# Four graph layers on eight cores: one second-norm root for the last four graphs, products of ones at the start, and a new order

**Profiler page.** The page is one execution under the profiler, slowest core; times in us unless marked ns, Lnnn a source line. Parts: engine busy times, 40 slices in busy tenths (PEclk is TensorE's granted clock), DMA queues, the critical chain, the costliest instruction groups (busy, mean ns, idle before and its releaser), DMA issues. The chain is left out here.

```text
span 144.1 us, 2705 instructions; the slowest of 8 cores (141.5 to 144.1 us)
## 1 busy us (share of the span) xinstructions
PE 124.3 (86%) x809; PEld 109.9 (76%) x809; DVE 92.7 (64%) x331; ACT 81.5 (57%) x191; POOL 80.9 (56%) x149
## 2 busy tenths in 40 slices
PE   0496859989999999999999998999999999987520
PEld 0284438568989988999998897999789999976310
DVE  2223685799875908659685479673569736588473
ACT  3335721399893499940669861658972078365330
POOL 8260068405999988438674178669050895470612
PEclk9999999999999999999999999999999999998555
DMA  2899996000000000000000000000100001001002
GB/s 52 182 266 319 329 351 250 5 0 0 7 2 0 0 5 0 0 7 0 0 0 0 0 5 0 0 0 9 73 0 0 0 0 45 34 0 48 27 0 73
DMA packets 2466, 7.52 MB, mean 52 GB/s; under 512 B 530, under 2 KB 915, under 8 KB 1939
## 3 DMA queue, kind: packets, MB, share of 16 engines
q1 hardware_dynamic: 2304, 7.34, 16.1%
q10 hardware_dynamic: 148, 0.02, 0.1%
HBM read 6.31 MB, written 1.05 MB: 51 GB/s over the span
## 5 line engine op out<-in xcount | busy, mean ns | idle before, releaser
L1227 POOL TENSOR_TENSOR rstd<-var,half 128x4 f32<-128x4 f32 (+1 forms) x20 | 19.0, 953 | 21.8 <-DVE var L911 21.5
L407 PE MATMUL ps_n<-h_hi,w_hi 128*128 128x256 f32 x72 | 21.4, 298 | 0.2
L409 PE MATMUL ps_n<-h_hi,w_lo 128*128 128x256 f32 x72 | 20.5, 285 | 0.0
L408 PE MATMUL ps_n<-h_lo,w_hi 128*128 128x256 f32 x72 | 20.5, 285 | 0.0
L820 ACT ACTIVATE x<-res,shift,rstd 128x128 f32<-128x128 f32 x36 | 14.7, 488 | 1.8 <-POOL shift L1238 1.8
L407 PEld LDWEIGHTS ps_n<-h_hi,w_hi 128*128 128x128 f32 x72 | 13.6, 189 | 0.7 <-issue 0.5
L408 PEld LDWEIGHTS ps_n<-h_lo,w_hi 128*128 128x128 f32 x72 | 13.6, 189 | 0.1
L409 PEld LDWEIGHTS ps_n<-h_hi,w_lo 128*128 128x128 f32 x72 | 13.6, 189 | 0.0
L895 DVE BATCH_NORM_STATS2 stats<-res 128x6 f32<-128x128 f32 x48 | 10.8, 282 | 1.8 <-POOL res L1311 1.4
L1274 POOL TENSOR_TENSOR s_sq<-right 128x12 f32<-128x12 f32 x4 | 2.0, 493 | 15.8 <-DVE right L1014 15.8
L407 PE MATMUL ps_r<-h_hi,w_hi 128*128 128x264 f32 x32 | 9.5, 296 | 0.0
(11 more groups left out here) (279 smaller groups left out, 401.5 us busy)
## 6 DMA issues: line engine op xcount, KB each, us to landing
inputs<-in_inputs SPq DMA_DIRECT2D x3, 1024.0 KB, 15.7
staging<-in_conv SPq DMA_DIRECT2D x1, 1152.0 KB, 12.5
out<-x SPq DMA_DIRECT2D x3, 256.0 KB, 2.0
staging<-in_gates SPq DMA_DIRECT2D x1, 576.0 KB, 14.0
inputs<-in_inputs SPq DMA_DIRECT2D x1, 512.0 KB, 5.9
inputs<-in_inputs SPq DMA_DIRECT2D x2, 256.0 KB, 9.7
matrices<-in_matrices SPq DMA_DIRECT2D x1, 256.0 KB, 10.0
out<-x SPq DMA_DIRECT2D x2, 128.0 KB, 1.7
```

Source lines behind the costliest of these rows:

```text
L407: pe.matmul(ps, wh, hi, start=start, stop=False)
L408: pe.matmul(ps, wh, lo, start=False, stop=False)
L409: return pe.matmul(ps, wl, hi, start=False, stop=stop)
L1227: pool.tensor_tensor(rstd[i][:, c], var[i][:, c], half[:, 0:b - a], ALU.pow).then_inc(s_rstd[i], 1)
```

**Starting point.**

- time of the kernel, median of 3 runs: 145.53 us (145.41 to 145.92)
- profiled execution, its time: 145.96 us
- profiled execution, span of the slowest core (0): 144.1 us
- spans of the other seven cores: 141.5 to 143.6 us
- TensorE busy on core 0: 124.3 us (86%)
- VectorE, ScalarE, GpSimd busy: 92.7, 81.5, 80.9 us

**Computes.**

```python
x = _layernorm(x + _L0_gnn_ref(x, nodemask, adj, L0_gnn_W))          # masked attention, scores times adj
x = _layernorm(x + _L1_gnn_ref(x, adj, L1_gnn_weight, L1_gnn_bias))  # adj @ (x @ weight) + bias
x = _layernorm(x + _L2_gnn_ref(x, adj, ...))                         # 17-tap convolution, message passing, GRU gates
x = _layernorm(x + _L3_gnn_ref(x, adj, L3_gnn_W, L3_gnn_b))          # relu(norm_adj @ (x @ W.T + b))

def _layernorm(x, axis=-1, eps=1e-05):
    m = jnp.mean(x, axis=axis, keepdims=True)
    v = jnp.var(x, axis=axis, keepdims=True)
    return (x - m) / jnp.sqrt(v + eps)
```

**Modification.** Norm 2 of graphs 12 to 15 gets one variance step, one root and one scale step over four columns instead of two of each over two columns (`mid` in place of `back` in what they wait for). VectorE fills a tile with ones first (`fill_ones`), and TensorE multiplies it with itself (`spin`), 256 columns at a time, into a bank that nothing reads: 22 products ahead of the first mask spread, 2 behind it and 8 behind the second. The third mask bank is `ps_3` instead of `ps_n`. All four compute engines get new lists of steps; the start and the end of the lists are shown.

```diff
--- before.py
+++ after.py
@@ -163,6 +163,7 @@
         conv = sb("conv", [W])
         conv_hi = sb("conv_hi", [W], F32R)
         conv_lo = sb("conv_lo", [W], F32R)
+        ones = conv_lo[:, 0:3 * P]
         gr = sb("gr", [W])
         gz = sb("gz", [W])
         gh = sb("gh", [W])
@@ -220,7 +221,7 @@
 
         def mask_bank(g):
 
-            return (ps_2, ps_h, ps_n, ps_z)[g]
+            return (ps_2, ps_h, ps_3, ps_z)[g]
 
         def earlier(bank_of, pieces, a):
 
@@ -232,6 +233,7 @@
         s_first_scores, s_first_x, s_first_adjt = sem("s_first_scores"), sem("s_first_x"), sem("s_first_adjt")
         s_first = {XT: s_first_scores, ADJ: s_first_scores, X: s_first_x, ADJT: s_first_adjt}
         s_mask_in, s_rows_in, s_w_se = sem("s_mask_in"), sem("s_rows_in"), sem("s_w_se")
+        s_ones_in = sem("s_ones_in")
         s_one_row, s_mask_bits, s_maskps, s_rowsps = sem("s_one_row"), sem("s_mask_bits"), sem("s_maskps"), sem("s_rowsps")
         s_wsum, s_whi, s_wlo = sem("s_wsum"), sem("s_whi"), sem("s_wlo")
         s_wlo_pool = sem("s_wlo_pool")
@@ -288,7 +290,11 @@
 
         def pieces_to(i, q):
 
-            return front(q) if i < 2 else back(q)
+            return front(q) if i < 2 else mid(q) if i == 2 else back(q)
+
+        def looks_to(i, q):
+
+            return back(q) if i == 2 else pieces_to(i, q)
 
         def by_vector(i, a):
 
@@ -296,6 +302,8 @@
 
         def shifts_to(i, q):
 
+            if i == 2:
+                return mid(q)
             pieces = FRONT if i < 2 else BACK
             return sum(a < q and not by_vector(i, a) for a, _ in pieces)
 
@@ -408,6 +416,12 @@
                 pe.matmul(ps, wh, lo, start=False, stop=False)
                 return pe.matmul(ps, wl, hi, start=False, stop=stop)
 
+            def spin(n):
+
+                pe.wait_ge(s_ones_in, 1)
+                for _ in range(n):
+                    pe.matmul(ps_n[:, 0:2 * P], ones[:, 0:P], ones[:, P:3 * P], start=True, stop=True)
+
             def spread_mask(g):
 
                 if g == 0:
@@ -478,6 +492,7 @@
 
                 pe.wait_ge(s_matrices, 16)
                 pe.wait_ge(s_centre, 1)
+                pe.wait_ge(s_mask, GROUPS)
                 pe.matmul(ps_3[:, 0:P], centre[:, :], w3, start=True, stop=True).then_inc(s_w3ps, 1)
 
             def turn_x2(g):
@@ -652,24 +667,25 @@
                 pe.matmul(col(out_bank(a), a), part(ADJT, a, b), col(bias3_d, a), start=True, stop=False)
 
 
-            spread_mask(0); spread_mask(1); spread_mask(2); interp(0, 2); interp(2, 4); scores(0, 2); scores(2, 4)
-            turn_prob(0, 2); spread_mask(3); attend(0, 2); turn_prob(2, 4); attend(2, 4); spread_rows(); aggregate(0, 2)
-            aggregate(2, 4); weigh1(0, 2); weigh1(2, 4); interp(4, 8); centred_weights(); scores(4, 8); turn_x2(0)
-            interp(8, 12); conv1(0); scores(8, 12); turn_prob(4, 8); message(0); attend(4, 8); taps(0, 0, 4)
-            taps(0, 4, 6); turn_prob(8, 12); turn_v(0); taps(0, 6, 10); attend(8, 12); distance(0); taps(0, 10, 16)
...
-            gates_conv(12, 14); gates_nmp(14, 16); gates_conv(14, 16); aggregate_bias(14, 15); weigh3(12, 14)
-            turn_y(12, 14); turn_y(14, 16); weigh3(14, 16); aggregate_bias(15, 16); aggregate3(12, 14)
-            aggregate3(14, 15); aggregate3(15, 16)
+            spin(12); spin(2); spin(2); spin(2); spin(2); spin(2); spread_mask(0); spin(2); spread_mask(1); spin(2)
+            spin(1); spin(1); spin(1); spin(1); spin(1); spin(1); interp(0, 2); interp(2, 4); scores(0, 2); scores(2, 4)
+            spread_rows(); turn_prob(0, 2); attend(0, 2); turn_prob(2, 4); attend(2, 4); spread_mask(2); spread_mask(3)
+            aggregate(0, 2); aggregate(2, 4); weigh1(0, 2); weigh1(2, 4); interp(4, 8); spin(1); spin(1); scores(4, 8)
+            turn_x2(0); centred_weights(); interp(8, 12); conv1(0); scores(8, 12); message(0); taps(0, 0, 4)
+            turn_prob(4, 8); taps(0, 4, 6); turn_v(0); attend(4, 8); taps(0, 6, 10); distance(0); turn_prob(8, 12)
+            taps(0, 10, 16); attend(8, 12); pass_messages(0); aggregate(4, 8); interp(12, 16); weigh1(4, 8)
...
+            aggregate3(8, 12); gates_nmp(12, 14); gates_conv(12, 14); gates_x(14, 16); gates_nmp(14, 16)
+            gates_conv(14, 16); turn_y(12, 14); turn_y(14, 16); weigh3(12, 14); weigh3(14, 16); aggregate_bias(15, 16)
+            aggregate_bias(14, 15); aggregate3(12, 14); aggregate3(14, 15); aggregate3(15, 16)
@@ -833,7 +849,7 @@
 
                 i = q % Q
                 act.wait_ge(s_lin3ps, back(GRAPHS))
-                act.wait_ge(s_scale3, back(GRAPHS))
+                act.wait_ge(s_scale3, GROUPS)
                 act.wait_ge(s_out3ps, ends(GRAPHS - Q))
                 act.activation(col(lin3_d, q), col(bank3(q), q), ACT.Identity, scale=scale3[:, i:i + 1]).then_inc(s_scaled, 1)
 
@@ -852,23 +868,23 @@
-            fetch(); take_mask(0); take_mask(1); take_inter(0, 2); take_inter(2, 4); take_mask(2); exps(0, 2)
-            take_probT(0, 2); exps(2, 4); take_probT(2, 4); high_parts(CONV1); high_parts(EVEN_A); high_parts(EVEN_B)
-            high_parts(ODD_A); take_mask(3); take_rows(); take_agg(0, 2); take_agg(2, 4); take_inter(4, 8); take_x2T(0)
-            take_inter(8, 12); exps(4, 8); take_h1(0); take_probT(4, 8); high_parts(ODD_B); high_parts(SUM_A)
-            high_parts(SUM_B); exps(8, 12); take_probT(8, 12); take_v(0); high_parts(GATES_A); high_parts(GATES_B)
...
-            take_gh(14, 16); gate_z(12, 14); gate_r(12, 14); gate_r(14, 16); gate_n(12, 14); gate_z(14, 16)
-            gate_n(14, 16); norm3(8, 12); norm2(12, 14); scale_last(15); relu_last(12, 14); norm2(14, 16)
-            relu_last(14, 15); relu_last(15, 16)
+            fetch(); take_mask(0); take_inter(0, 2); take_inter(2, 4); exps(0, 2); take_probT(0, 2); exps(2, 4)
+            take_probT(2, 4); take_mask(1); take_mask(2); high_parts(CONV1); high_parts(EVEN_A); high_parts(EVEN_B)
+            take_mask(3); take_rows(); high_parts(ODD_A); take_agg(0, 2); take_agg(2, 4); high_parts(ODD_B)
+            high_parts(SUM_A); take_inter(4, 8); take_x2T(0); take_inter(8, 12); take_h1(0); high_parts(SUM_B)
+            high_parts(GATES_A); exps(4, 8); take_probT(4, 8); take_v(0); exps(8, 12); shift_x2T(0); take_probT(8, 12)
...
+            take_nmp(3); norm3(4, 8); take_gh(12, 14); gate_r(12, 14); gate_z(12, 14); take_gh(14, 16); gate_n(12, 14)
+            gate_r(14, 16); gate_z(14, 16); gate_n(14, 16); norm3(8, 12); norm2(12, 14); scale_last(15)
+            relu_last(12, 14); norm2(14, 16); relu_last(14, 15); relu_last(15, 16)
@@ -899,7 +915,7 @@
 
                 lo = slot(i, a)
                 c = slice(lo, lo + b - a)
-                dve.wait_ge(s_stats[i], pieces_to(i, b))
+                dve.wait_ge(s_stats[i], looks_to(i, b))
                 free(dve, s_shift[i], shifts_to(i, b - slots(i)))
                 free(dve, s_rstd[i], pieces_to(i, b - slots(i)))
                 held()
@@ -918,6 +934,9 @@
                     dve.tensor_scalar((col2 if i == 0 else col)(out, q), (col2 if i < 2 else col)(src, q), mv[i][:, j, 0:1], rstd[i][:, j:j + 1],
                                       ALU.subtract, ALU.mult).then_inc(done, 1)
 
+            def fill_ones():
+                dve.memset(ones.bitcast(F32), 1.0).then_inc(s_ones_in, 1)
+
             def masked_keys():
 
                 dve.wait_ge(s_mask_in, 16)
@@ -1093,7 +1112,7 @@
             def scale_lin3(a, b):
 
                 dve.wait_ge(s_lin3ps, back(b))
-                dve.wait_ge(s_scale3, back(b))
+                dve.wait_ge(s_scale3, mid(b))
                 free(dve, s_out3ps, ends(b - Q))
                 if a == LAST[0]:
                     i = a % Q
@@ -1136,24 +1155,24 @@
-            masked_keys(); degrees(0); logits(0, 2); logits(2, 4); residual0(0, 2); residual0(2, 4); moments(0, 0, 2)
-            low_parts(CONV1); moments(0, 2, 4); centre_matrix(); norm0(0, 2); norm0(2, 4); degrees(1); residual1(0, 2)
-            residual1(2, 4); moments(1, 0, 2); moments(1, 2, 4); take_centred(); norm1(0, 2); norm1(2, 4); logits(4, 8)
-            low_x2T(0); low_parts(EVEN_A); low_parts(EVEN_B); logits(8, 12); take_emb(0); low_h1(0); bias_msg(0)
...
-            moments3(4, 8); moments(3, 4, 8); near_neighbours(3); scale_lin3(8, 12); conv_even(3); low_nmp(3)
-            conv_low(3); relu3(8, 12); moments3(8, 12); moments(3, 8, 12); keep(12, 14); reset_gate(12, 14)
-            reset_gate(14, 16); update(12, 14); keep(14, 16); update(14, 16); moments2(12, 14); moments2(14, 16)
-            moments(2, 12, 14); moments(2, 14, 16); scale_lin3(12, 14); scale_lin3(14, 16); residual3(12, 14)
+            fill_ones(); masked_keys(); logits(0, 2); logits(2, 4); residual0(0, 2); residual0(2, 4); moments(0, 0, 2)
+            moments(0, 2, 4); norm0(0, 2); norm0(2, 4); low_parts(CONV1); residual1(0, 2); residual1(2, 4)
```

(80 more changed lines are left out.)

**Effect.** New time over old: 1.0408, so slower.

The changed kernel takes 151.54 us (median of 4 runs, 150.58 to 152.49) against 145.64 us: a ratio of 1.0408, with a 95% interval of 1.037 to 1.0446. It is 5.9 us slower.

What follows compares the result with a forecast made beforehand. The prediction took TensorE to set the pace from about 30 us, leaving the latency chains before and behind that stretch to move. It summed 145.5 - 2.0 + 0.2 = 143.7 us, range 142.2 to 145.2 us.

Steps and rivals of the forecast that it cites:

- from about 30 us on TensorE sets the pace, so the new order can win little there: From about 30 us: TensorE busy 19.93 of 20 us, no necessary product removed, so the new order can win little.
- losing way: Half-speed ones delay the first feature product 1 us, clock falls before aggregations, tail loses 0.4 us: 146.4 us; slower 0.09.
- the products of ones bring the clock up and save 1.5 to 2 us: Before about 30 us: ones raise TensorE's clock before features land, saving 1.5 to 2 us of some 6 us at half speed.
- moving the degree sums and small steps out of the front gives 0.2 us: Front chain: moving VectorE's degree sums, CONV1 low part and centring out of it may give 0.2 us more.
- The tail: End: four-column root takes 1.16 instead of 0.70 us; third scale expected within 0.4 us of 136.23 us, rather later.

**Why the prediction was wrong.**

The forecast was 143.7 us (142.2 to 145.2 us), 2 us faster; the kernel became 5.9 us slower, at 151.54 us.

**The main cause.** The new order puts VectorE's four row minima of graphs 8 to 11 beside four subtractions of GpSimd. Each minimum then lasts 1.11 to 1.36 us instead of 0.29 us, about the length of one of GpSimd's instructions (1.29 us). The exponentials come late, TensorE waits 2.3 us for them at 40 us, and on six of the eight cores its clock falls from the upper to the lower level behind the wait (on core 6 0.73 and 0.50 between 44 and 48 us). With GpSimd made to start after the minima, and every step in its place, the kernel took 147.85 us. So the overlap costs 3.4 to 3.7 of the 5.9 us. With the wait kept and filled by products of ones the kernel took 149.3 us, so about half of this cost is the clock.

The cores of single executions show the same parts. From the first tap product of the convolution to the last convolution product of the gates it takes 94.4 to 94.5 us on all eight cores before and 97.5 to 97.6 us on all eight with GpSimd held. In the changed kernel it takes 99.4 us on cores 5 and 7, whose granted clock stays at 1.00 behind the wait, 100.3 to 100.9 us on cores 1, 3 and 6, and 101.7 to 101.8 us on cores 0, 2 and 4, where the lower level lasts longest (0.59, 0.50, 0.50 and 0.70 in the four stretches of 2 us from 40 us on core 0). So the stretched minima alone cost 1.8 us, and the lower clock adds 0.9 to 2.4 us where it comes. With the wait filled by ones it takes 99.4 us on all eight.

The Trainium skill says in its page SBUF — State Buffer, section SBUF: two separate sides, that VectorE and GpSimd share one pair of ports by an exclusive lock, and that of a VectorE operation with two SBUF inputs and a GpSimd operation that reads SBUF the one that starts first blocks the other for its whole instruction. The trace agrees for the minima, which read two tiles in SBUF and follow each other at GpSimd's 1.29 us. It does not hold for every GpSimd operation: beside a power of 2.91 us (changed kernel, core 0, from 57.81 us) a VectorE subtraction with two SBUF inputs took its usual 0.69 us.

**The step "from about 30 us on TensorE sets the pace, so the new order can win little there".** This is the step that failed. It was right that little could be won there, but the sum put what could be lost there at nothing, even in its losing way. TensorE was busy for 19.93 of 20 us, and that was read as if it were so with any order. It says only that the old order kept each input ahead of it; it says nothing of how long the other engines' operations last once they stand beside others. The stretch above, 94.5 us before and 99.4 to 101.8 us after, carries the loss. The trace before had the sign in it: beside the same subtractions of GpSimd VectorE's variance step over four columns took 1.10 us instead of 0.17 us (core 0, from 37.71 us).

**The step that the products of ones bring the clock up and save 1.5 to 2 us.** Right in mechanism and nearly in size, wrong in what it left out. On seven cores the first two feature products of 256 columns take 0.59 to 0.60 us together instead of 1.19 us, so the clock was up; on core 6 they still take 1.05 us. (The forecast took the 1.19 us for one product, and likewise the 1.03 us of a later pair over 512 columns; its ratio of one half stands.) From the first feature product to the first aggregation it takes 10.0 to 11.4 us (10.7 us on average over the cores), against 11.3 to 12.9 us (12.1 us) in the same kernel without the ones: 1.4 us are saved. The clock falls again in this stretch: on cores 0, 3, 4 and 5 the second pair's attention products take 1.19 us, as before. But the ones hold the first feature products up by 1.7 us on average (from 7.0 to 8.7 us), the 22 leading ones alone taking 5.06 us on most cores, at about half speed; the forecast had such a delay only in its losing way. Without the ones the kernel took 150.8 us, 0.7 us less, and with GpSimd held as well 0.4 us less. On core 6, where the clock came up last, the first tap product starts at 34.5 us, against 30.9 to 32.6 us on the others. The losing way named in the forecast had a delay of 1 us and 0.4 us for the tail in it, which add up to 146.9 us and not to its 146.4 us, and it missed the overlap.

**The step that moving the degree sums and small steps out of the front gives 0.2 us.** No such gain is seen. Without ones and with GpSimd held, the way from the first feature product to the first aggregation takes 11.4 to 12.9 us against 11.2 to 12.8 us before. From there to the first tap product it is 12.8 us instead of 14.2 to 14.4 us, but that is work postponed: the transposes and attention products of graphs 4 to 7 (0.60 and 1.06 us) now stand behind the first taps. The moved steps were not put back alone.

**The tail.** The forecast was that one root over four columns would do little, at most 0.4 us to the worse. On cores 0, 2, 4 and 6, the three slowest among them, that held: from the last convolution product to the end it is 15.2 to 15.4 us after and 15.0 to 15.3 us before. On cores 1, 3, 5 and 7 it is 15.8 us after, 0.5 to 0.9 us more than before; there the clock fell at 134 to 136 us and not at 142 to 144 us. The root over four columns and the third scale in the changed kernel, core 6:

```profile
139.92 1.01 POOL L1246 TENSOR_TENSOR rstd<-var,half 128x4 f32<-128x4 f32 x1 [2.39 <-DVE var L927]
...
142.25 0.34 DVE L1119 TENSOR_SCALAR lin_d<-ps,scale 128x128 f32<-128x128 f32 x1
```

The merged root was not run alone, so its own share inside these sums is not shown.

**What remains.** With GpSimd held and no ones, the kernel took 147.5 us, 1.8 us over the kernel before. Between the first tap product and the last convolution product of the gates it takes 97.5 us, 3.1 us more than before. Of these, 1.7 us are the postponed products, 0.8 us is a wait for x1 of graphs 4 to 7, and 0.5 us is the aggregation behind this wait, whose eight products take 1.56 us instead of 1.05 us. The front is 1.1 us shorter on average over the cores, which leaves 2.0 us, close to the 1.8 us measured. Which steps of the new lists cause the wait was not tried.

**What to carry to other kernels.**

A step moved in VectorE's list must be priced with GpSimd's neighbours at its new place: an operation with two SBUF inputs can last as long as the GpSimd instruction beside it, here more than four times its length. An operation whose length varies within one trace (0.17 and 1.10 us for the same step before the change) shows where that happens. An engine that is always busy in the profile shows that the present order is good, not that any order is. The wait of 2.3 us on TensorE cost 1.8 us where the clock stayed up behind it and 2.7 to 4.2 us where it fell. And products that only warm the clock must end before the first input lands, or they are a delay of their own.

**What was not expected of the hardware.**

Which engine pays depends on which instruction started first. The minima began while a subtraction of GpSimd was running and grew from 0.29 to 1.36 us, while GpSimd's four hardly changed (5.14 us beside the minima, 5.01 us without them). In the kernel before, on core 0, VectorE's sum over h started at 38.72 us, just ahead of GpSimd's third subtraction: the sum took its 0.41 us, and the three subtractions took 4.02 us together, against 3.77 us for three in the run of that kernel with the minima late. The stretching strikes other operations with two SBUF inputs too (with GpSimd held, 1.63 us instead of 0.69 us for the product with the adjacency), and the variance step, which has one (1.10 us instead of 0.17 us). The residual, whose two large inputs lie in PSUM and SBUF, took 1.13 us for four graphs beside the same subtractions (core 4 with GpSimd held) and 1.12 us without them (core 6 of the changed kernel).

The products of ones at the start bring the clock up at different times. The first 22 take 4.23 us on core 7 and 4.6 to 5.1 us on the others, and on core 6 the feature product 9 us after the first of them still ran at the lower level. The clock did not fall on every core behind the same wait either: it stayed up on cores 5 and 7.
